# At most four indirect transfers in flight on GpSimd, and later places for the edge scans

## The chip, the cores and the metric

One core of a Trainium2 chip runs the whole program. Its engines are TensorE (PE), VectorE (DVE), ScalarE (ACT), GpSimd (POOL) and SyncE (SP); they work side by side and wait for each other by semaphores. Data moves between HBM and the on-chip memory (SBUF) by DMA: most transfers are issued by SP, those whose rows are picked by a list of indices by POOL. The metric is the device time of the program in microseconds, the median of several runs.

## The reference

The input is 16 images of 64 channels and 56 x 56 points. Three steps follow each other:

```python
h = _L0_tok_ref(x, ...)           # a gate over 3x3 patches: t * sigmoid(relu(t W1 + b1) W2 + b2), times W3
h = concatenate([cls_tok, h])     # 3137 tokens an image, 50176 nodes in all
h = h + _L0_attn_ref(layernorm(h), ...)   # a linear recurrence along an image's tokens
h = h + _L0_ffn_ref(layernorm(h), ..., edge_index)
```

The last step is a mixture of four experts whose weights come from a graph attention. The graph has 262144 drawn edges between the first 16384 nodes, and a loop at each node:

```python
e     = leaky_relu(a_src[src] + a_dst[dst])
e_max = segment_max(e, dst);  ee = exp(e - e_max[dst]);  denom = segment_sum(ee, dst)
agg   = segment_sum(h[src] * (ee / denom[dst]), dst) + b_gat
scores = layernorm(agg)...mean over heads;  g = softmax of the two best of four
out   = sum over experts of g[expert] * (gelu(x W1 + b1) W2 + b2)
```

What matters here is `h[src]`: one row of 24 numbers (96 bytes) has to be fetched for each of the 262144 edges, and the rows stand at random places.

## The kernel before

Each engine has its own program, written out in order, and no scheduler changes it.

**Front.** The images are worked off in 56 steps of two lanes (a loop over `s` on each engine). A step computes the gated patches, the recurrence and the projections of 8 image rows for each lane, and SP stores a table of node rows, `table`. In the meantime DVE sorts the edges by their end node and finds where each node's edges begin (`SEARCH_AT`, `PLACE_AT`), for which POOL gathers 128 blocks (L716). After that POOL scatters a value per node to its first edge (L726, 128 transfers, 118 of them before the first gather, 10 after the first chunk). Each transfer of these kinds takes one index for each of the 128 partitions.

**Edges.** The sorted edges lie on 128 partitions in 2048 columns. POOL gathers one column with one transfer, 128 rows of `table` (L745, 2048 transfers). A chunk has 128 columns (the last two have 96 and 32), 17 chunks in all, and the gathered rows go to one half of `ring`, in turn. When a chunk is there, DVE runs `scan(k)` over it (from L1537, its first instruction L1555), which makes running maxima and sums along the columns; ACT has a part of it (L1065). The result goes from `res` to `partial` in HBM (SP, L547), and `scan_used` tells POOL that the half of `ring` is free for chunk k + 2 (L743), and SP that it may store and load the next `raw` (L542). POOL's transfers of one kind count on one or two semaphores, and nobody waits for them before the consumer does.

**Where the scans stand.** `SCAN_AFTER_STEP` places scan k behind a front step on DVE, ACT and SP. `SCAN_AFTER_PAIR` places it behind a pair of the expert stage, which follows the front: 49 pairs of 2 x 512 tokens, 33 of nodes without edges and then 16 of nodes with edges. Scans without a place there come after all pairs. An engine that reaches a scan whose chunk isn't gathered waits there, with the later steps or pairs behind it.

**End.** After the last scan, POOL gathers the rows at which partitions meet (L749, L752), and then the last edge of each node, one transfer for 128 nodes (L759, 128 transfers in five batches). DVE makes the gates from them, and the expert outputs are weighted and stored.

Of the kernel before, what the change touches and what calls it, by code (L numbers as in the profile page):

```python
# [33 lines left out]
P = 128  # L34
# [84 lines left out]
RAW_AT = 30  # L119
PSUM_FROM = GRAPH_STEPS + 4  # L120
EARLY_STEPS = 17
SCAN_AFTER_STEP = {31: 0, 36: 1, 41: 2, 46: 3, 51: 4, 57: 5}
SCAN_AFTER_PAIR = {0: 6, 8: 7, 13: 8, 22: 9, 33: 10, 42: 11}


def turn_source(phase, back):
# [16 lines left out]
def build(nc, x, cls_tok, tokW1, tokb1, tokW2, tokb2, tokW3, tokb3, A_diag, Bmat, Cmat, Dvec, dtv,  # L143
# [12 lines left out]
    with ctx:  # L156
# [173 lines left out]
        def bank(n, k=1):  # L330
# [1 line left out]

        names = """consts pads_zero edges_in weights_in cls_ps cls_sb cls_in cls_st par_act par_dve wp1
            turned sorted_part half_turned upper_copied prev_ready prev_done prev_read keys_st samples_ready samples_read hist_done
            rowbase_in rowbase_done search_ready block_in searched starts_ready starts_st next_in ends_in place_f_ready
            place_turned place_ready own_in0 own_in1 rows_ready scattered zeroed arow_in
            x0 x1 x2 conv_done h1_done g_ps gate_done prod_done tok_done hT_done cent_done sq_done
            var_done std1_done u_done bu_done fin_read y_done co_done h2_done cent2_done sq2_done var2_done ln2_done
            std2_done xn_done tmH_done tmX_done tmH_out tmX_out tm_st0 tm_st1 front_over
            raw0 raw1 gath0 gath1 scan_used res_st0 res_st1 ex_in ex_done  # L340
            ends_ready endsT_done cin_ready exT_in exT_done cin_done fix_in fix_ex fix_exd fixed_ready fixed_st
            expert_in th_in g_sq g_std g_e g_ex gt_ready gt_st ffx0 ffx1 ff0 ff1 out0 out1 hid_done hh_done s_done yT_done
            y_done2 y_read y_copied yst0 yst1 yo_done rows_in nrow0 nrow1 node_used w_in w_ex
            yin0 yin1 yin2 yin3 yb_read
            halves_gated halves_summed halves_out""".split()
        S = {n: sem(n) for n in names}
# [1 line left out]
        own_in = [S["own_in0"], S["own_in1"]]  # L348
        tm_st = [S["tm_st0"], S["tm_st1"]]
        raws = [S["raw0"], S["raw1"]]  # L350
        gath = [S["gath0"], S["gath1"]]
        res_st = [S["res_st0"], S["res_st1"]]
        ffx = [S["ffx0"], S["ffx1"]]
        ff = [S["ff0"], S["ff1"]]
        ost = [S["out0"], S["out1"]]
        yst = [S["yst0"], S["yst1"]]
        nrows = [S["nrow0"], S["nrow1"]]
        yin = [S[f"yin{n}"] for n in range(4)]

        WEIGHT_LOADS = 44  # L360
# [7 lines left out]
        def node_count(n):  # L368

            return 16 * sum(b - a for a, b in NODE_BATCHES[n % 2:n + 1:2])  # L370

        def x_loads(s):

# [47 lines left out]
        def _(sp):  # L421
# [3 lines left out]
            n = [0]  # L425
# [127 lines left out]
            for s in range(NSTEP + 4):  # L553
                if s == SORT_AT:
                    sp.wait_ge(S["sorted_part"], 16)
                    d(keys_d.rearrange("(p a) b -> p (a b)", a=SAMPLES), keys[SORTED_IN]).then_inc(S["keys_st"], 16)
                j = stage(s, 4)
                if j is not None:
                    store_step(j)
                if j is not None and 0 < j < GRAPH_STEPS:  # L560
                    load_own(j - 1)
                if j == GRAPH_STEPS - 1:
                    load_own(j)
                    sp.sem_inc(S["rows_ready"], 1)
                if s + SLOTS < NSTEP:
                    sp.wait_ge(S["prod_done"], TILES * (s + 1))
                    load_rows(s + SLOTS)
                search_moves(s)
                if s == RAW_AT:
                    sp.wait_ge(S["scattered"], 16 * P)  # L570
# [96 lines left out]
        def _(pool):  # L667
# [42 lines left out]
            g.nop().then_inc(S["pads_zero"], 1)  # L710


            pool.wait_ge(S["keys_st"], 16)
            pool.wait_ge(S["search_ready"], 1)
            for k in range(P):
                g.indirect_dma_start(out=blocks[:, k, :], out_offset=None, in_=keys_d[:, :],  # L716
                                     in_offset=off(ap=place[:, k:k + 1], axis=0)).then_inc(S["block_in"], 16)
            pool.wait_ge(S["block_in"], 16 * P)
# [6 lines left out]
            def scatter(k):  # L725
                g.indirect_dma_start(out=adst_d, out_offset=off(ap=place[:, k:k + 1], axis=0),  # L726
                                     in_=own_a[:, k, :], in_offset=None).then_inc(S["scattered"], 16)

            for j in range(EARLY_STEPS):
                wait(pool, own_in[j % 2], own_count(j))  # L730
                for k in TILES_AFTER[j]:
                    scatter(k)
            pool.wait_ge(S["rows_ready"], 1)
            g.indirect_dma_start(out=arow[:, :], out_offset=None, in_=table[0:GRAPH_NODES, :],
                                 in_offset=off(ap=idx[:, 0:1], axis=0)).then_inc(S["arow_in"], 16)
            for k in range(SCHUNKS):
                if k == 1:
                    for j in range(EARLY_STEPS, GRAPH_STEPS):
                        wait(pool, own_in[j % 2], own_count(j))
                        for tile_k in TILES_AFTER[j]:  # L740
                            scatter(tile_k)
                if k >= 2:
                    pool.wait_ge(S["scan_used"], k - 1)  # L743
                for j in range(FROM[k], FROM[k] + SIZES[k]):
                    g.indirect_dma_start(out=ring[k % 2][:, j - FROM[k], :], out_offset=None, in_=table[0:GRAPH_NODES, :],  # L745
                                         in_offset=off(ap=src_i[:, j:j + 1], axis=0)).then_inc(gath[k % 2], 16)
            for q in range(2):
                pool.wait_ge(res_st[q], 16 * len(SIZES[q::2]))
            g.indirect_dma_start(out=fix[:, :], out_offset=None, in_=partial[0:EDGES, :],  # L749
# [5 lines left out]
            for n, (j0, j1) in enumerate(NODE_BATCHES):  # L755
                if n >= 2:
                    pool.wait_ge(S["node_used"], n - 1)
                for j in range(j0, j1):
                    g.indirect_dma_start(out=nrow[n % 2][:, j - j0, :], out_offset=None, in_=partial[:, :],  # L759
                                         in_offset=off(ap=ends_i[:, j:j + 1], axis=0)).then_inc(nrows[n % 2], 16)  # L760


        @block.tensor
# [439 lines left out]
        def _(dve):  # L1203
# [333 lines left out]
            def scan(k):  # L1537
                q = k % 2
                n = SIZES[k]
                dve.wait_ge(gath[q], gathered(k))  # L1540
                dve.wait_ge(raws[q], 16 * (k // 2 + 1))
                rv = ring[q][:, 0:n, :].rearrange("p c w -> p w c")
                ov = res[q][:, 0:n, :].rearrange("p c w -> p w c")
# [287 lines left out]
            for n, (k0, k1) in enumerate(NODE_BATCHES):  # L1831
                K = k1 - k0
                nr = nrow[n % 2][:, 0:K, :]
                ks_n = slice(k0, k1)
                T = th[:, 0:K, :]
                old, new, summed = sw[:, 0, 0:K, :], sw[:, 1, 0:K, :], msum[:, 0:K, :]

                def heads(t):
                    return t.rearrange("p k (h x) -> p k h x", x=EXPERTS)

                def wide(t):
                    return t.unsqueeze(3).broadcast_to([P, K, HEADS, EXPERTS])

                dve.wait_ge(nrows[n % 2], node_count(n))
# [67 lines left out]
```

## Time and profile before

| | us |
|---|---|
| median of 3 runs | 3990.62 |
| range of the runs | 3978.86 to 3998.08 |
| the profiled execution | 3998.08 |
| its span on the core | 3996.0 |
| POOL busy in the span | 2474.0 (62%) |
| DVE busy in the span | 2242.7 (56%) |
| PE busy in the span | 1936.6 (48%) |

The span runs from the core's first to its last instruction. A busy time is the sum of an engine's instructions; how it lies in time is told by slices, windows and timelines. Of an indirect transfer, POOL's busy time is the time in which the engine makes its descriptors; the data moves afterwards, and "landing" counts from the instruction's start until the semaphore has all its counts. Idle time "issue" is idle time for which the profile shows no releaser.

### The profile page before, as it was taken

The page shows a single profiled execution, that of the slowest core. Times are in us where ns is not written, and L with a number is a line of the kernel's source. Part 1 is how long each engine was busy: PE and PEld are TensorE (multiplying, and loading weights), DVE is VectorE, ACT ScalarE, POOL GpSimd, SP SyncE. Part 2 cuts the span into 40 slices and gives each one's busy share as a digit, 9 for nine tenths or more (in the row PEclk, how much of TensorE's full clock was granted, in tenths as well). Part 3 has the DMA queues.
Part 4 walks back from the last instruction along what each step waited for, and adds up shares of the span by engine and source line. Part 5 has one row for each costly group of instructions (what it writes and reads, how often), then busy time and mean ns, then how long its engine had stood idle before and what let it go on. Part 6 is the DMA issues. An engine that isn't in the chain of part 4 may idle for free.

```text
span 3996.0 us, 28035 instructions
## 1 busy us (share of the span) xinstructions
PE 1936.6 (48%) x7631; PEld 846.2 (21%) x7631; DVE 2242.7 (56%) x3946; ACT 1171.0 (29%) x1736; POOL 2474.0 (62%) x2473
## 2 busy tenths in 40 slices
PE   0442118989877668677671176073864600000034
PEld 0111113433322223222220032031321200000023
DVE  8889887888766676666766555143421020210355
ACT  0220005646544434344341154052553500000000
POOL 1000007747777777777777777777777777777673
PEclk9975559989989889888895698596977855555577
DMA  4110004544444434434413333132332411101134
GB/s 109 26 25 0 0 11 81 92 75 89 80 69 81 80 71 76 82 64 83 81 32 61 42 79 77 15 88 52 82 102 60 136 28 10 28 9 26 39 114 126
DMA packets 652064, 247.83 MB, mean 62 GB/s; under 512 B 552276, under 2 KB 632708, under 8 KB 649476
## 3 DMA queue, kind: packets, MB, share of 16 engines
q1 hardware_dynamic: 573988, 216.76, 22.9%
q0 software_dynamic: 77920, 29.29, 7.2%
q8 instruction: 62, 1.02, 0.1%
q14 instruction: 94, 0.77, 0.1%
HBM read 152.68 MB, written 91.71 MB: 61 GB/s over the span
## 4 chain that ended last, share of the span: by engine, by line
POOL 53%; issue 19%; PE 12%; DVE 9%; DVEq 5%; ACT 1%; DMA 0%; SPq 0%; POOLq 0%; ACTq 0%
POOL ring L745 51%; DVE res L1252 5%; DVEq L1254 5%; POOL ring L759 2%; PE ps L841 2%; PE ps L831 2%; PE ps L856 1%; PE ps L1006 1%; DVE res L1253 1%; PE ps L882 1%; PE ps L890 1%; PE ps L833 0%; PE ps L861 0%; PE ps L925 0%; PE ps L904 0%
## 5 line engine op out<-in xcount | busy, mean ns | idle before, releaser
L745 POOL DMA_INDIRECT ring<-table,src_i x2048 | 2028.0, 990 | 673.8 <-issue 673.8
L716 POOL DMA_INDIRECT ring<-keys_d,place x128 | 144.5, 1129 | 636.7 <-DVEq L1209 594.8
L1555 DVE TENSOR_TENSOR_SCAN ad<-ns,cad,raw 128x128 f32<-128x128 f32 (+2 forms) x68 | 26.6, 452 | 829.0 <-DMA ring<-table,src_i 829.0
L945 PE MATMUL ps<-arena 64*128 64x512 f32 x800 | 221.3, 676 | 497.4 <-ACT arena L1140 256.2
L841 PE MATMUL ps<-arena,w 64*128 64x448 f32 x896 | 251.2, 640 | 173.5 <-DVE arena L1598 110.9
L1065 ACT ACTIVATE ex<-ex 128x1024 f32<-128x1024 f32 (+2 forms) x17 | 17.1, 1006 | 920.4 <-DVE ex L1570 920.4
L992 PE MATMUL ps<-ident,ends 128*20 128x128 f32 x6 | 1.5, 418 | 579.9 <-DVEq L1787 579.9
L1140 ACT ACTIVATE arena<-ps,arena 128x1024 f32<-128x1024 f32 x200 | 213.2, 1115 | 127.2 <-PE ps L945 126.9
L856 PE MATMUL ps<-arena,w 128*64 128x448 f32 x896 | 216.4, 606 | 41.6 <-issue 41.6
L1598 DVE TENSOR_TENSOR arena<-arena,ps 128x448 f32<-128x448 f32 x297 | 172.2, 617 | 111.9 <-ACT ps L1059 111.8
L1059 ACT ACTIVATE ps<-ps,tb 128x448 f32<-128x448 f32 x297 | 169.6, 605 | 200.3 <-PE ps L841 180.4
L1612 DVE TENSOR_TENSOR_SCAN arena<-ps,carry,arena 128x448 f32<-128x448 f32 x122 | 130.7, 1131 | 163.8 <-ACT arena L1106 163.7
L1252 DVE TENSOR_TENSOR res<-res 128x512 f32<-128x512 f32 (+1 forms) x259 | 208.0, 803 | 13.2
L726 POOL DMA_INDIRECT adst_d<-res,place x128 | 151.6, 1185 | 95.0 <-DVEq L1534 53.5
L945 PEld LDWEIGHTS ps<-arena 64*128 64x128 f32 x800 | 75.2, 203 | 636.2 <-ACT arena L1140 268.0
L1758 DVE TENSOR_TENSOR arena<-ps,arena 128x1024 f32<-128x1024 f32 x68 | 83.3, 1225 | 222.1 <-PE ps L967 221.3
L1253 DVE TENSOR_TENSOR res<-res 128x512 f32<-128x512 f32 (+1 forms) x259 | 206.5, 797 | 0.0
L956 PE MATMUL ps<-arena 128*64 128x512 f32 x800 | 194.4, 607 | 0.0
L831 PE MATMUL ps<-arena,w 128*64 128x448 f32 x896 | 185.0, 555 | 0.0
L801 PE MATMUL ps<-ident,res 128*128 128x128 f32 x224 | 54.0, 422 | 243.2 <-DVE res L1275 193.2
L1147 ACT ACTIVATE arena<-ps,arena 128x512 f32<-128x512 f32 x200 | 126.6, 684 | 137.4 <-PE ps L956 137.2
L1059 ACT ACTIVATE arena<-ps,tb 128x448 f32<-128x448 f32 x207 | 121.4, 631 | 136.3 <-PE ps L841 110.9
(338 smaller groups left out, 3935.9 us busy)
## 6 DMA issues: line engine op xcount, KB each, us to landing
arena<-in_x SPq DMA_DIRECT2D x304, 110.0 KB
ring<-table,src_i POOLq DMA_INDIRECT x2048
partial<-res SPq DMA_DIRECT2D x15, 1536.0 KB, 6.0
arena<-in_x SPq DMA_DIRECT2D x160, 140.0 KB
outputs_d<-arena SPq DMA_DIRECT2D x32, 512.0 KB, 2.9
arena<-outputs_d SPq DMA_DIRECT2D x32, 512.0 KB, 4.9
arena<-xnT SPq DMA_DIRECT2D x100, 128.0 KB
arena<-h_tok SPq DMA_DIRECT2D x50, 256.0 KB
```

Of the source, the lines that this page charges most:

```text
L745: g.indirect_dma_start(out=ring[k % 2][:, j - FROM[k], :], out_offset=None, in_=table[0:GRAPH_NODES, :], in_offset=off(ap=src_i[:, j:j + 1 ...
L831: mm(o[lower_upper(z), :], w1[:, i, :], tap_view(s, 2 * i + z), start=i == 0, stop=False, skip_group_check=True)
L841: mm(bank(1 + (2 * i + z) % 3)[:, 0:CHUNK], w2[lower_upper(z), i * P:(i + 1) * P], h1[lower_upper(z), :], start=True, stop=True).then_inc( ...
L856: mm(bank(4)[lower_upper(z), 0:CHUNK], w3[:, i, :], prod[:, 2 * i + z, :], start=i == 0, stop=False, skip_group_check=True)
L945: m = mm(hid[ee % 2][:, z * NT:(z + 1) * NT], fw1[lower_upper(z), ee, :], xf[q][lower_upper(z), :], start=True, stop=True)
L956: m = mm(sy[lower_upper(h), t * NT:(t + 1) * NT], fw2[:, ee, :], hh[k % 2][:, z, ee, :], start=True, stop=True)
L1059: a(gate_of(s, t), bank(1 + t % 3)[:, 0:CHUNK], ACT.Sigmoid, bias=tb2[:, t // 2:t // 2 + 1])\
L1140: a(hh[k % 2][:, :, ee, :], hid[ee % 2].rearrange("p (z n) -> p z n", z=2), ACT.Gelu, bias=fb1[:, ee:ee + 1]).then_inc(S["hh_done"], 1)
L1252: v.tensor_tensor(d4[:, :, 0:halves], low, high2, ALU.min)
L1253: v.tensor_tensor(d4[:, :, halves:size], high, low2, ALU.max)
L1254: v.drain()
L1598: v.tensor_tensor(r3(prod[:, t, :]), tap_view(s, t), r3(gate_of(s, t)), ALU.mult)\
```

## The change

It has two parts.

**Holds.** Transfers of POOL are taken in groups of two, and the groups count on two semaphores in turn. Ahead of each group, from the third on, a new instruction waits until the group two before it has landed: `hold` is a `wait_ge` and a `nop` that is kept as an instruction of its own, so it stands in POOL's program as one semaphore instruction. It is put ahead of the search gathers (62 holds), the scatters (62), the edge gathers (1022, across chunk borders too) and the node gathers (62): 1208 holds. At most four such transfers are then in flight. The consumers wait for both semaphores of a pair in place of one.

**Places.** Scans 1 to 5 stand behind front steps 37, 43, 49, 54 and 59 in place of 36, 41, 46, 51 and 57; scans 8 to 10 behind pairs 20, 31 and 41 in place of 13, 22 and 33; scan 11, which stood behind pair 42, comes after all pairs. Scans 0, 6 and 7 stay. The number of steps, pairs, scans and transfers is the same.

```diff
-SCAN_AFTER_STEP = {31: 0, 36: 1, 41: 2, 46: 3, 51: 4, 57: 5}
-SCAN_AFTER_PAIR = {0: 6, 8: 7, 13: 8, 22: 9, 33: 10, 42: 11}
+SCAN_AFTER_STEP = {31: 0, 37: 1, 43: 2, 49: 3, 54: 4, 59: 5}
+SCAN_AFTER_PAIR = {0: 6, 8: 7, 20: 8, 31: 9, 41: 10}
+GROUP = 2
...
+            def hold(done, value):
+
+                pool.wait_ge(done, value)
+                g.nop(nofuse=True)
+
+            def group_landed(done, n):
+
+                if n % GROUP == 0 and n >= 2 * GROUP:
+                    m = n // GROUP
+                    hold(done[m % 2], 16 * GROUP * (m // 2))
+                return done[n // GROUP % 2]
...
+            def gather_group(k, i):
+
+                half = i // GROUP % 2
+                if i % GROUP == 0 and i >= 2 * GROUP:
+                    hold(gath[k % 2][half], (gathered(k) - 16 * SIZES[k]) // 2 + 16 * (i // GROUP // 2 * GROUP))
+                elif i % GROUP == 0 and k:
+                    hold(gath[1 - k % 2][half], gathered(k - 1) // 2)
+                return gath[k % 2][half]
...
             for k in range(P):
+                done = group_landed(search, k)
                 g.indirect_dma_start(out=blocks[:, k, :], out_offset=None, in_=keys_d[:, :],
-                                     in_offset=off(ap=place[:, k:k + 1], axis=0)).then_inc(S["block_in"], 16)
...
                 for j in range(FROM[k], FROM[k] + SIZES[k]):
+                    done = gather_group(k, j - FROM[k])
                     g.indirect_dma_start(out=ring[k % 2][:, j - FROM[k], :], out_offset=None, in_=table[0:GRAPH_NODES, :],
-                                         in_offset=off(ap=src_i[:, j:j + 1], axis=0)).then_inc(gath[k % 2], 16)
+                                         in_offset=off(ap=src_i[:, j:j + 1], axis=0)).then_inc(done, 16)
...
                 for j in range(j0, j1):
+                    done = node_group(n, j)
...
-                dve.wait_ge(gath[q], gathered(k))
+                for done in gath[q]:
+                    dve.wait_ge(done, gathered(k) // 2)
```

On POOL, before, at the border between chunks 1 and 2 of the edge gathers (`ring<-table,src_i`; the name in brackets is the semaphore that the transfer, or an instruction just ahead of it, waits for):

```order
L726 DMA adst_d<-res,place 262272x4 [waits own_in0]
L726 DMA adst_d<-res,place 262272x4 x3
L745 DMA ring<-table,src_i 128x24 x128
L745 DMA ring<-table,src_i 128x24 [waits scan_used]
L745 DMA ring<-table,src_i 128x24 x127
```

And now at the same border (before, the first two rows are the last scatters, behind chunk 0):

```order
L785 DMA ring<-table,src_i 128x24 [waits gath10]
L785 DMA ring<-table,src_i 128x24
L785 DMA ring<-table,src_i 128x24 [waits gath11]
L785 DMA ring<-table,src_i 128x24
L785 DMA ring<-table,src_i 128x24 [waits scan_used,gath10]
L785 DMA ring<-table,src_i 128x24
L785 DMA ring<-table,src_i 128x24 [waits gath11]
L785 DMA ring<-table,src_i 128x24
L785 DMA ring<-table,src_i 128x24 [waits gath00]
```

A run of 127 transfers with no wait has become groups of two with a wait ahead of each; `gath00` and `gath01` are the two semaphores of even chunks, `gath10` and `gath11` those of odd ones.

On SP, before, around the store of scan 1's result (`partial<-res1`; `arena<-in_x` are the image rows of a step to come, `table<-arena` the node rows of a step done):

```order
L481 DMA arena<-in_x 64x7x55
L486 DMA arena<-zrow 128x58
L487 DMA arena<-zrow 64x56
L477 DMA arena<-in_x 64x10x56
L478 DMA arena<-in_x 64x10x56
L479 DMA arena<-in_x 64x8x55
L480 DMA arena<-in_x 64x8x55
L481 DMA arena<-in_x 64x8x55
L547 DMA partial<-res1 128x3072
L542 DMA raw1<-adst_d 128x512
```

And now around the same store:

```order
L484 DMA arena<-in_x 64x8x55
L486 DMA arena<-zrow 128x58
L487 DMA arena<-zrow 64x56
L480 DMA arena<-in_x 64x10x56
L481 DMA arena<-in_x 64x10x56
L482 DMA arena<-in_x 64x8x55
L483 DMA arena<-in_x 64x8x55
L484 DMA arena<-in_x 64x8x55
L550 DMA partial<-res1 128x3072
L545 DMA raw1<-adst_d 128x512
```

The store and the load of `raw` behind it stand one front step later: other image rows are loaded ahead of them. The store of scan 3 stands three steps later in the same way.

## Rows read from the trace of the kernel before

**Rows 1.** Page, part 2: busy tenths of DVE and POOL in 40 slices.

```profile
DVE  8889887888766676666766555143421020210355
...
POOL 1000007747777777777777777777777777777673
```

**Rows 2.** Page, part 4: the chain that ended last.

```profile
POOL 53%; issue 19%; PE 12%; DVE 9%; DVEq 5%; ACT 1%; DMA 0%; SPq 0%; POOLq 0%; ACTq 0%
```

**Rows 3.** Page, part 5: L745; out<-in xcount, busy, mean ns, idle before.

```profile
L745 POOL DMA_INDIRECT ring<-table,src_i x2048 | 2028.0, 990 | 673.8 <-issue 673.8
```

**Rows 4.** L745: duration min/median/max ns, first and last start.

```profile
L745 POOL DMA_INDIRECT ring<-table,src_i x2048: 941/947/4421, 1030.4 to 3744.0; - x187
```

**Rows 5.** Timeline of POOL: start, us, engine line op, tiles, idle before.

```profile
2888.38 0.95 POOL L745 DMA_INDIRECT ring<-table,src_i  x1 [0.30 <-issue]
...
2893.91 0.95 POOL L745 DMA_INDIRECT ring<-table,src_i  x1 [3.15 <-issue]
```

**Rows 6.** Chain in order of time: start, us, what; the idle pieces.

```profile
1177.05 4.45 issue
...
3556.84 3.14 issue
```

**Rows 7.** Waits of DVE: waited for, us in total, times, longest.

```profile
DVE ad L1555 <- DMA ring<-table,src_i: 829.0, 10, 142.9
```

**Rows 8.** Stretch: PE, PEld, DVE, ACT, POOL busy us (instructions), clock, DMA.

```profile
2938.00:3400.00 462.00, 153.08 (x712) 68.73 (x712) 43.62 (x86) 129.78 (x152) 344.41 (x357) 0.67 0.27 71
```

**Rows 9.** Landing of L759 in 3770:3780, 3820:3830 and 3910:3920.

```profile
DMA to landing us min/median/max: 2.3/2.3/2.4
DMA to landing us min/median/max: 4.3/5.0/6.2
DMA to landing us min/median/max: 4.1/5.6/6.5
```

**Rows 10.** Landings over the whole span: L759, then L547.

```profile
DMA to landing us min/median/max: 2.2/2.4/6.9
...
DMA to landing us min/median/max: 2.3/6.0/6.3
```

**Rows 11.** Chain, 3766 to 3770: the handover from a landing.

```profile
3766.59 2.54 DMA partial<-fixed,idx
3769.13 0.26 issue
```

**Rows 12.** L748 of POOL's sequencer, and its engine's last edge gather.

```profile
L748 POOLq EVENT_SEMAPHORE  x1: 17/17/17, 3730.0 to 3730.0; - x1
...
3744.03 0.94 POOL L745 DMA_INDIRECT ring<-table,src_i  x1 [0.30 <-issue]
```

**Rows 13.** DVE's last step before the search, and POOL's first transfer.

```profile
607.00 0.23 DVE L1456 CAST place<-msg 128x128 int32<-128x128 f32 x1
...
608.14 1.41 POOL L716 DMA_INDIRECT ring<-keys_d,place  x1 [594.77 <-DVEq L1209]
```

**Rows 14.** DMA issues: count, KB each, median us to landing.

```profile
partial<-res SPq DMA_DIRECT2D x15, 1536.0 KB, 6.0
...
raw<-adst_d SPq DMA_DIRECT2D x15, 256.0 KB, 6.6
```

**Rows 15.** Waits of POOL, columns as in rows 7.

```profile
POOL arow L734 <- SPq L564: 0.3, 1, 0.3
```

**Rows 16.** Scans 0, 1 and 3 start on DVE; scan 3's store.

```profile
1297.71 1.61 DVE L1555 TENSOR_TENSOR_SCAN ad<-ns,cad,raw 128x128 f32<-128x128 f32 x4
...
1461.33 1.61 DVE L1555 TENSOR_TENSOR_SCAN ad<-ns,cad,raw 128x128 f32<-128x128 f32 x4
...
1785.59 1.61 DVE L1555 TENSOR_TENSOR_SCAN ad<-ns,cad,raw 128x128 f32<-128x128 f32 x4
...
1809.26 0.32 SPq L547 DMA_DIRECT2D partial<-res  x1
```

**Rows 17.** L745 from 1030.0 to 1895.5: five chunks and one transfer.

```profile
L745 POOL DMA_INDIRECT ring<-table,src_i x641: 941/947/4421, 1030.4 to 1895.0; - x161
```

More of the change, by code:

```diff
@@ L334, in build @@
             turned sorted_part half_turned upper_copied prev_ready prev_done prev_read keys_st samples_ready samples_read hist_done
-            rowbase_in rowbase_done search_ready block_in searched starts_ready starts_st next_in ends_in place_f_ready
-            place_turned place_ready own_in0 own_in1 rows_ready scattered zeroed arow_in
+            rowbase_in rowbase_done search_ready search0 search1 searched starts_ready starts_st next_in ends_in place_f_ready
+            place_turned place_ready own_in0 own_in1 rows_ready scattered0 scattered1 zeroed arow_in
             x0 x1 x2 conv_done h1_done g_ps gate_done prod_done tok_done hT_done cent_done sq_done
@@ L339, in build @@
             std2_done xn_done tmH_done tmX_done tmH_out tmX_out tm_st0 tm_st1 front_over
-            raw0 raw1 gath0 gath1 scan_used res_st0 res_st1 ex_in ex_done
+            raw0 raw1 gath00 gath01 gath10 gath11 scan_used res_st0 res_st1 ex_in ex_done
             ends_ready endsT_done cin_ready exT_in exT_done cin_done fix_in fix_ex fix_exd fixed_ready fixed_st
             expert_in th_in g_sq g_std g_e g_ex gt_ready gt_st ffx0 ffx1 ff0 ff1 out0 out1 hid_done hh_done s_done yT_done
-            y_done2 y_read y_copied yst0 yst1 yo_done rows_in nrow0 nrow1 node_used w_in w_ex
+            y_done2 y_read y_copied yst0 yst1 yo_done rows_in nrow00 nrow01 nrow10 nrow11 node_used w_in w_ex
             yin0 yin1 yin2 yin3 yb_read
@@ L350, in build @@
         raws = [S["raw0"], S["raw1"]]
-        gath = [S["gath0"], S["gath1"]]
+        gath = [[S["gath00"], S["gath01"]], [S["gath10"], S["gath11"]]]
+        search = [S["search0"], S["search1"]]
+        scattered = [S["scattered0"], S["scattered1"]]
         res_st = [S["res_st0"], S["res_st1"]]
@@ L356, in build @@
         yst = [S["yst0"], S["yst1"]]
-        nrows = [S["nrow0"], S["nrow1"]]
+        nrows = [[S["nrow00"], S["nrow01"]], [S["nrow10"], S["nrow11"]]]
         yin = [S[f"yin{n}"] for n in range(4)]
@@ L366, in build, with node_count @@
         off = bass.IndirectOffsetOnAxis
-        def node_count(n):
-            return 16 * sum(b - a for a, b in NODE_BATCHES[n % 2:n + 1:2])
+        def node_count(n, half, upto):
+            return 16 * sum(j // GROUP % 2 == half for a, b in NODE_BATCHES[n % 2:n + 1:2] for j in range(a, min(b, upto)))
         def x_loads(s):
@@ L569, in _ @@
                 if s == RAW_AT:
-                    sp.wait_ge(S["scattered"], 16 * P)
+                    for done in scattered:
+                        sp.wait_ge(done, 16 * P // 2)
                     load_raw(0)
@@ L710, in _, with node_group @@
             g.nop().then_inc(S["pads_zero"], 1)
+            def hold(done, value):
[6 more added lines that the diff above has]
+                return done[n // GROUP % 2]
+            def node_group(n, j):
+                half = j // GROUP % 2
+                if j % GROUP == 0:
+                    of = n if j - 2 * GROUP >= NODE_BATCHES[n][0] else n - 1
+                    if of >= 0:
+                        hold(nrows[of % 2][half], node_count(of, half, j - GROUP))
+                return nrows[n % 2][half]
+            def gather_group(k, i):
[5 more added lines that the diff above has]
+                return gath[k % 2][half]
             pool.wait_ge(S["keys_st"], 16)
@@ L715, in _ @@
             for k in range(P):
+                done = group_landed(search, k)
                 g.indirect_dma_start(out=blocks[:, k, :], out_offset=None, in_=keys_d[:, :],
-                                     in_offset=off(ap=place[:, k:k + 1], axis=0)).then_inc(S["block_in"], 16)
-            pool.wait_ge(S["block_in"], 16 * P)
+                                     in_offset=off(ap=place[:, k:k + 1], axis=0)).then_inc(done, 16)
+            for done in search:
+                pool.wait_ge(done, 16 * P // 2)
             g.nop().then_inc(S["searched"], 1)
@@ L723, in _, with scatter @@
             pool.wait_ge(S["zeroed"], 32)
-            def scatter(k):
+            def scatter(k, done):
                 g.indirect_dma_start(out=adst_d, out_offset=off(ap=place[:, k:k + 1], axis=0),
-                                     in_=own_a[:, k, :], in_offset=None).then_inc(S["scattered"], 16)
+                                     in_=own_a[:, k, :], in_offset=None).then_inc(done, 16)
+            n = 0
             for j in range(EARLY_STEPS):
@@ L731, in _ @@
                 for k in TILES_AFTER[j]:
-                    scatter(k)
+                    scatter(k, group_landed(scattered, n))
+                    n += 1
             pool.wait_ge(S["rows_ready"], 1)
@@ L740, in _ @@
                         for tile_k in TILES_AFTER[j]:
-                            scatter(tile_k)
+                            scatter(tile_k, group_landed(scattered, n))
+                            n += 1
                 if k >= 2:
@@ L758, in _ @@
                 for j in range(j0, j1):
+                    done = node_group(n, j)
                     g.indirect_dma_start(out=nrow[n % 2][:, j - j0, :], out_offset=None, in_=partial[:, :],
-                                         in_offset=off(ap=ends_i[:, j:j + 1], axis=0)).then_inc(nrows[n % 2], 16)
+                                         in_offset=off(ap=ends_i[:, j:j + 1], axis=0)).then_inc(done, 16)
         @block.tensor
@@ L1842, in wide @@
                     return t.unsqueeze(3).broadcast_to([P, K, HEADS, EXPERTS])
-                dve.wait_ge(nrows[n % 2], node_count(n))
+                for half in range(2):
+                    dve.wait_ge(nrows[n % 2][half], node_count(n, half, k1))
                 seq(lambda: v.tensor_tensor(new, nr[:, :, 0:HEADS], self_e[:, ks_n, :], ALU.max),
```

## The prediction

> **What bounds the kernel now.** I read the page's parts 1 and 2 first. No engine is busy for two thirds of the span, but POOL's slices stand at 7 tenths from the tenth to the thirty-seventh without a break, while DVE's are down to 0 to 2 from the thirtieth on, the two last excepted [rows 1]. The chain that ended last gives POOL 53% and "issue" 19% [rows 2]. The page's part 5 says what that 19% mostly is: all the idle time before the 2048 edge gathers, 673.8 us, is "issue", none is a wait for `scan_used` or for a landing [rows 3]. So POOL runs on its own from 1030.4 to 3745.0 us [rows 4]: a gather takes 0.95 us, 0.30 us lie between two [rows 5], and 2714.6 / 2048 = 1.325 us is the mean pace, some gathers being longer and 15 idle pieces of 3.1 to 5.4 us being in it, (3556.84 - 1177.05) / 14 = 170 us or 128 transfers apart [rows 5, 6]. DVE waits 829.0 us for gathers, ahead of 10 scans [rows 7], and is busy for 43.62 of the 462 us from 2938 to 3400 [rows 8]. What ends the kernel is the number of POOL's transfers times their pace, then about 250 us of end work. Any time added per transfer is paid 2048 times; DVE, PE and ACT have room in that stretch.
>
> **The change part by part.**
>
> *The hold at its normal cost.* A group starts after the last transfer of the group two before has landed. That transfer started three transfers earlier, 3 x 1.25 = 3.75 us at the undisturbed pace. It lands 2.3 to 2.4 us after its start where nothing disturbs it [rows 9, 10]. POOL's next transfer then starts 0.26 us after a landing, if it waits for it directly [rows 11]. That makes 2.66 us, so 1.09 us are to spare. Does the hold cost time of its own? POOL's sequencer passed a waiting instruction, 17 ns long, at 3730.0 while its engine went on with gathers until one that started at 3744.03 [rows 12]: 14 us at 1.25 us each, it runs about eleven transfers ahead, and a hold takes that lead down to four. The lower end is therefore 0. The upper end comes from POOL's first transfer of the search: DVE's last step before it ended at 607.23 and the transfer started at 608.14, with a separate waiting instruction ahead of it and nothing in the queue, 0.91 us [rows 13]. That is 0.65 us over the direct handover; paid in full on each of the 1146 holds outside the search it would be 745 us. At the usual landing even 2.35 + 0.91 = 3.26 us stay under 3.75, so the value lies near the lower end. A landing that takes half a microsecond more uses the slack up, and a hold that comes just behind one loses a little. I take 0.05 us a hold, 1146 x 0.05 = 57 us. This is the softest term.
>
> By the Trainium skill ("DMA: Bandwidth & Descriptors", Anatomy of one DMA) such a transfer costs about 2.0 us fixed plus bytes / 436e3, that is 2.03 us for 12 KB. By that alone no hold would ever wait and this term and the next would be 0; the rows above show 2.4 us as the median and 6.9 us as the longest.
>
> *Late landings in the edge gathers.* Before, a late landing cost POOL nothing. Now it stops POOL. When are they late? Each scan stores 1536 KB (landing 6.0 us in the median, 6.3 at most) and loads 256 KB of `raw` (6.6 us) at the same moment [rows 10, 14], on the same DMA engines. What that does to a gather of 12 KB is not shown for L745, whose landings have no row. The node gathers have them: beside loads of `outputs_d` they land in 5.0 to 5.6 us in the median and 6.2 to 6.9 at most [rows 9, 10]. With 6.5 us, a hold releases 6.5 + 0.26 = 6.76 us after the start, 3.0 us late; after that the queue is empty and all is landed. One such event for each of 16 stores among the gathers: 16 x 3.0 = 48 us. The bounds are 0 (a gather slips past the store) and 16 x (6.9 + 0.91 - 3.75) = 65 us.
>
> *Late landings in the node gathers.* Five of the eighteen stretches of 10 us between 3770 and 3950 have a median landing above 4 us, the two shown at 5.0 and 5.6 [rows 9]. At 5.0 us four transfers take 1.25 + 5.0 + 0.26 = 6.5 us in place of 5.0, 30% more: 50 us become 65, 15 us more, which the last gates and the output wait for. The bounds are 0 (DVE and PE have this time for other halves) and 20.
>
> *More instructions.* 1208 instructions are added to some 2435 transfers. The idle pieces of 3.15 us stand 128 transfers apart [rows 5, 6]. If that is 128 instructions of POOL's, 1208 / 128 = 9.4 more such pieces come, 9 x 3.2 = 29 us. If it belongs to the transfers and not to the instructions, none comes. I take 29, since before the change nearly every instruction was a transfer and the rows can't tell the two apart; the bounds are 0 and 29.
>
> The Trainium skill ("Runtime: NRT & Kernel Launch", Instruction fetch mechanics) has instructions fetched in blocks of 256, and the crossing "mostly hidden"; by that this term is 0. The rows have a gap at every 128, which isn't hidden, whatever it is.
>
> *The search and the scatters.* They have 124 holds. The search ends in a wait of DVE, and the scatters end just as SP gives the table free (POOL waits 0.3 us there [rows 15]), so what they lose moves the first gather too: their share of the small term, 62 x 0.05, is in the 57 us, and 62 x 0.05 = 3 us of the search stay under the rounding.
>
> *The moved scans.* They can only cost if POOL then waits for `scan_used`. Scan 0 starts at 1297.71, scan 1 at 1461.33, five steps later; a scan takes 1809.26 - 1785.59 = 23.7 us, so a step takes (163.6 - 23.7) / 5 = 28 us [rows 16]. The tightest place is scan 3, which moves by three steps, 84 us. Before, it ended at 1809.3, and POOL began chunk 5, which needs it, at 1895.0 [rows 16, 17]: 86 us of slack. At the old pace 2 us are left. At the new pace chunk 5 begins later by 5/16 of what the gathers lose, some 40 us, and the slack grows. So this costs nothing. On the other side, DVE's 829 us of waiting get shorter in the middle, and longer nowhere that ends the kernel. The pairs that stood behind scan 11 now run before it, in time in which DVE waits anyhow; the work behind the last scan is the same. I count 0, with bounds of -5 and +10. If the holds cost nothing at all, this edit has no cover left, and the same 2 us are its margin.
>
> **Sum.** 57 + 48 + 15 + 29 = 149 us, nearly all on POOL. The profiled execution took 3998.08 us (span 3996.0, so 2 us lie around it), and becomes 4147. The median of the runs is 7 us lower than the profiled one, so the forecast is 4140 us, 3.7% slower. With the bounds of all terms it could be anything from 3985 to 4860.
>
> **The rivals.**
>
> *The holds are covered and only real lateness counts.* For it: the sequencer's lead and 1.09 us of slack. Against: a waiting instruction ahead of every second transfer is something that this trace never has in a stream. Then 48 + 15 = 63 us, about 4055 us.
>
> *Nothing changes.* The landing of 2.4 us at a pace of 1.25 us means that only two are in flight most of the time, so a limit of four may do nothing: the change would not do what it says. Against: the store of each scan. 3990 to 4010 us.
>
> *The handover is exposed.* A hold takes the sequencer's lead away; if it needs its 0.91 us each time and this lies behind the previous transfer's end in place of beside it, each hold costs up to 0.65 us. With half of that on 1146 holds: 372 + 92 = 464 us, about 4455 us.
>
> *Faster.* POOL itself could pay now for having transfers without a bound in its queue: the 15 idle pieces of 3.2 us and more would be waits for room in the descriptors' memory, and gathers that take longer than 947 ns (mean 990 ns, up to 4421) would be the same on a small scale [rows 3, 4, 6]. Holding first would remove both: 19 x 3 = 57 us over all transfers, and 2048 x 0.043 = 88 us, together 145 us against the holds' 50. It decides from the point where these stalls are worth more than the late landings, and gives about 3900 us. For it: the pieces come at a fixed count. Against: they come when only two or three transfers are in flight, so a bound of four would not be what frees room.
>
> **How the numbers follow.** Forecast 0.55, with its own range of 4070 to 4230. Covered 0.20. Nothing 0.09. Exposed 0.08. Faster 0.08. A change of under 0.5%, about 20 us, can't be told from none. The first, second and fourth are slower: 0.83; same 0.09; faster 0.08. The range of 4020 to 4280 takes in the forecast and the covered case and leaves out the three others.
>
> **What would show it.** The waits of POOL should name a landing of `ring<-table,src_i` as the releaser of a few dozen gathers, with 2 to 3 us each, at the moments of the stores of `partial`. The page should have the span's growth between the first and the last L785 gather, about 130 us, with a mean duration near 990 ns still. The 3.2 us pieces should come about every 85 gathers if they count instructions, and every 128 if they count transfers. POOL must not wait for `scan_used`. If many gathers show 0.5 us or more between them in quiet stretches, such as 3400 to 3745, the handover is exposed; if the mean duration falls or the 3.2 us pieces are gone, the rival that ends faster is right. A POOL that waits for DVE in chunks 3 to 7 would mean that the moved scans were priced wrongly.

## The result: 3.0% slower

| | before | changed |
|---|---|---|
| median of the runs, us | 3987.2 (3978.86 to 3998.08) | 4109.21 (4102.31 to 4111.44) |
| span of the profiled execution, us | 3996.0 | 4107.1 |
| first edge gather to last, starts, us | 1030.4 to 3744.0 | 1026.1 to 3851.6 |
| idle before the edge gathers, us | 673.8 | 793.3 |

The ratio is 1.0303, with a 95% interval of 1.0284 to 1.0322. Of thirteen executions of the changed kernel on record, twelve lie between 4098.56 and 4115.84 us; one took 4758.51, counts as a slow run and is left out. The forecast was 4140 us, with a range of 4020 to 4280: 149 us more than the profiled execution of before, where the two medians differ by 122 and the two spans by 111.

Of the changed kernel: the chain that ended last and the page's row of the edge gathers (out<-in xcount, busy us, mean ns, idle before and its main releaser), then the columns of [rows 4] and of [rows 7]:

```profile
DMA 47%; POOL 15%; issue 13%; PE 10%; DVE 9%; DVEq 5%; ACT 1%; POOLq 0%; SPq 0%; ACTq 0%
...
L785 POOL DMA_INDIRECT ring<-table,src_i x2048 | 2020.3, 986 | 793.3 <-issue 440.6
...
L785 POOL DMA_INDIRECT ring<-table,src_i x2048: 938/944/5134, 1026.1 to 3851.6; - x187
...
DVE ad L1597 <- DMA ring<-table,src_i: 938.4, 11, 150.6
```

L785 is the edge gather that was L745. The chain now runs through landings of transfers where it ran through POOL's own instructions [rows 2]: POOL waits for its gathers to land. The stretch of the 2048 gathers has grown from 2714.6 to 2826.5 us (last start plus 0.95, less the first), which is as much as the span has grown: the first gather starts 4.3 us earlier, and what follows the last one takes 3.5 us more (254.6 against 251.1). The busy time has not grown, 2020.3 us against 2028.0. DVE waits 938.4 us in place of 829.0, so nothing on DVE, PE or ACT sets the end, as before.

POOL's waits, us in total, times and longest:

```profile
POOL ring L785 <- issue: 440.6, 1325, 3.7
POOL ring L785 <- DMA ring<-table,src_i: 352.7, 723, 5.0
...
POOL ring L800 <- DMA ring<-partial,ends_i: 26.7, 50, 3.2
```

Each gap holds the 0.305 us that lie between two transfers where nothing waits (38.7 us over 127 gaps of the node gathers in `e9_two_counts_only`, below). So of the 352.7 us the landings cost 352.7 - 723 x 0.305 = 132 us, and the other gaps, 440.6 - 1325 x 0.305 = 36 us, are 28 us of the idle pieces that come every 128 transfers and 8 us of short waits. Before, there were 673.8 - 2048 x 0.305 = 49 us of the pieces alone. The balance of the stretch is then 132 + 36 - 49 - 8 (busy time) = 111 us, against 112 read. The node gathers lose 26.7 - 50 x 0.305 = 11 us in the same way, of which the 3.5 us above are all that can reach the end. No wait of POOL for `scan_used` is among its waits.

A long wait, with what happened on SP (timelines: start, us, engine line op, tiles, idle before and its releaser):

```profile
2494.42 0.33 SPq L550 DMA_DIRECT2D partial<-res  x1
...
2494.37 0.94 POOL L785 DMA_INDIRECT ring<-table,src_i  x1 [0.30 <-issue]
...
2496.87 1.02 POOL L785 DMA_INDIRECT ring<-table,src_i  x1 [0.30 <-issue]
2502.46 0.94 POOL L785 DMA_INDIRECT ring<-table,src_i  x1 [4.57 <-DMA ring<-table,src_i]
```

SP issues the store of 1536 KB at the moment at which POOL starts a gather (2494.37). The hold ahead of the gather at 2502.46 waits for that one and the one ahead of it; it comes 8.09 us after the later of them, where 3.75 are normal. The timeline has 16 gaps of over 3 us that are named as waits for a landing, one behind each of 16 stores, of 4.3 us in the mean; without the usual 0.305 they are 63 us. The other 132 + 8 - 63 = 77 us (the 8 are named "issue" in this view) are 119 short waits with gaps of up to 2.9 us, all but one of them before 3150, where SP's other transfers are under way. That those transfers make the landings late is likely and not shown: no run takes them away.

No store slips past the gathers: ahead of 15 of the 16 long waits SP issues the store about 0.05 us after a gather has started, as at 2494.42 here, and it did so in the kernel before too. What ties the two together is open.

### The profile page after: what moved, and what is told of

It reads as the page before. It is cut to its first block, busy times and chain, and to the rows that moved or that the text cites. A ratio compares the mean times of both kernels' runs of the same rounds, so it can differ in the third digit from the quotient of the medians.

```text
span 4107.1 us, 29248 instructions
## 1 busy us (share of the span) xinstructions
PE 1929.5 (47%) x7631; PEld 843.2 (21%) x7631; DVE 2243.7 (55%) x3946; ACT 1168.6 (28%) x1734; POOL 2458.7 (60%) x2473
## 4 chain that ended last, share of the span: by engine, by line
DMA 47%; POOL 15%; issue 13%; PE 10%; DVE 9%; DVEq 5%; ACT 1%; POOLq 0%; SPq 0%; ACTq 0%
DMA ring<-table,src_i 44%; POOL ring L785 13%; DVE res L1293 5%; DVEq L1295 5%; DMA ring<-partial,ends_i 2%; PE ps L882 2%; PE ps L872 1%; PE ps L897 1%; PE ps L1047 1%; DVE res L1294 1%; POOL adst_d L762 1%; PE ps L923 1%; PE ps L931 0%; PE ps L874 0%; PE ps L842 0%
## 5 line engine op out<-in xcount | busy, mean ns | idle before, releaser
L785 POOL DMA_INDIRECT ring<-table,src_i x2048 | 2020.3, 986 | 793.3 <-issue 440.6
L1597 DVE TENSOR_TENSOR_SCAN ad<-ns,cad,raw 128x128 f32<-128x128 f32 (+2 forms) x68 | 26.5, 452 | 938.5 <-DMA ring<-table,src_i 938.4
L800 POOL DMA_INDIRECT ring<-partial,ends_i x128 | 132.1, 1032 | 54.1 <-DMA ring<-partial,ends_i 26.7
```

## The experiments

Each kernel ran on the same chip as runs of the kernel before, whose medians there lay between 3984.4 and 3986.5 us. Not all kernels ran on one chip, so across experiments the ratios are the safer comparison.

**Which part does it?** The first has the holds and the old places:

```diff
-SCAN_AFTER_STEP = {31: 0, 37: 1, 43: 2, 49: 3, 54: 4, 59: 5}
-SCAN_AFTER_PAIR = {0: 6, 8: 7, 20: 8, 31: 9, 41: 10}
+SCAN_AFTER_STEP = {31: 0, 36: 1, 41: 2, 46: 3, 51: 4, 57: 5}
+SCAN_AFTER_PAIR = {0: 6, 8: 7, 13: 8, 22: 9, 33: 10, 42: 11}
```

> The changed kernel with its holds, but with the scans at their old places. Theory (the holds cost it all, the places cost nothing): 4105 to 4115 us, as the changed kernel, with POOL waiting for landings as often as there and never for scan_used. Rival (the later places cost part of it, by a scan that frees the ring too late or by pairs and steps pushed behind): the time falls by 20 us or more, under 4090. Second rival (the later places save time once gathers are slower): over 4120.

Measured: 4109.9 us (4108.08 to 4116.01), ratio 1.0309, interval 1.0292 to 1.0326. With the holds in place the scans' places make no difference, and the 16 gaps of over 3 us are there too.

The second is the kernel before with the new places (the same edit, the other way round).

> The kernel before with the later places of the scans and no hold. Theory (the places have their cover in POOL's stream, 2 us of slack at chunk 5): 3985 to 3995 us. Rival (POOL comes to wait for scan_used of scan 3 or 4 in each of two or three chunks): 4000 to 4030 us, with a wait of POOL for DVE in chunks 3 to 7.

Measured: 3986.35 us (3979.81 to 3992.01), ratio 0.9994, interval 0.9983 to 1.0005. No difference in the time, but the rival's wait is there, once. POOL's waits and its timeline:

```profile
POOL ring L745 <- DVEq L1590: 6.6, 1, 6.6
...
1894.62 0.94 POOL L745 DMA_INDIRECT ring<-table,src_i  x1 [6.60 <-DVEq L1590]
```

This is chunk 5's first gather; L1590 ends scan 3. The prediction had 2 us of slack left at this very place, and the trace has 6.6 us of wait. So the place was right and the size was off by 9 us.

**Is it the waiting or the instructions?** Here each hold waits for a semaphore that has been full since the sort:

```diff
-                pool.wait_ge(done, value)
+                pool.wait_ge(S["keys_st"], 16)
                 g.nop(nofuse=True)
```

> The changed kernel in which each of the 1208 holds waits for a semaphore that is long satisfied, so the instructions are there and nothing is held. Theory (a waiting instruction that is satisfied costs POOL's stream nothing, the sequencer being ahead, and the 3.2 us pieces count transfers): 3985 to 3995 us, the pieces still 128 transfers apart. Prediction's own step (pieces count instructions, and 0.05 us a hold): +29 and up to +57, 4020 to 4075 us, pieces 85 transfers apart.

Measured: 3969.39 us (3967.76 to 3975.72), ratio 0.9958, interval 0.9944 to 0.9972. The 1208 instructions cost nothing at all, and the kernel is faster than before. Neither expectation had that. Its waits of POOL:

```profile
POOL ring L785 <- issue: 652.8, 2047, 3.2
...
POOL ring L785 <- DVEq L1632: 10.0, 1, 10.0
```

No landing is waited for. The scan's wait at chunk 5 is now 10.0 us, since POOL is earlier. The waits for landings are therefore worth at least 4109.21 - 3969.39 = 140 us, more than the whole slowdown, and something else in the change gives some 20 us back.

**How wide must the window be?** Groups of four let 8 transfers be in flight.

```diff
-GROUP = 2
+GROUP = 4
```

> The changed kernel with groups of four in place of two: 8 transfers in flight, half as many holds. Theory (what costs is the wait for late landings): a hold now has 6.25 us until the landing it waits for is due, so the 119 short waits of 0.1 to 3 us go (-78 us) and the 16 long ones shrink from 4 us to 1 or 1.5 (-40 us); 3995 to 4010 us. Rival (what costs is the hold as an instruction, whenever it comes): half of the holds leave half of the cost, 4050 us. Rival (a bound of any size costs, since POOL loses its lead): about 4100.

Measured: 3977.58 us (3972.69 to 3984.13), ratio 0.9977, interval 0.9967 to 0.9986. That is 17 us under the theory's lower end, by the same unknown 20 us. What the theory says of the waits can be read:

```profile
POOL ring L785 <- DMA ring<-table,src_i: 113.1, 354, 1.5
```

113.1 - 354 x 0.305 = 5 us are lost to landings in place of 132, and no wait is longer than 1.5 us. Both rivals (half the instructions, half the cost; any bound costs) fall.

The other direction is a window of two, `GROUP = 1`.

> The changed kernel with groups of one: two transfers in flight, a hold ahead of every one. It measures the handover from a landing to the next transfer in the stream. A transfer may start 2.35 us (landing) plus the handover h after the start of the one two before, so the pace is (2.35 + h) / 2. Theory (direct handover, h = 0.26): 1.31 us, little over the undisturbed 1.25, and with the late landings (16 of them 5.2 us long in place of 4, and many short ones) some 4250 us in all. Rival (the handover through a waiting instruction is exposed, h = 0.91): 1.63 us a transfer, 780 us more on the edge gathers, 4750 us or more.

Measured: 4976.32 us in its one run. In a stretch where no other engine has much to do, POOL's timeline reads:

```profile
3901.29 0.94 POOL L785 DMA_INDIRECT ring<-table,src_i  x1 [0.93 <-DMA ring<-table,src_i]
3902.54 0.94 POOL L785 DMA_INDIRECT ring<-table,src_i  x1 [0.30 <-issue]
3904.34 0.94 POOL L785 DMA_INDIRECT ring<-table,src_i  x1 [0.86 <-DMA ring<-table,src_i]
3905.59 0.94 POOL L785 DMA_INDIRECT ring<-table,src_i  x1 [0.30 <-issue]
3907.60 0.94 POOL L785 DMA_INDIRECT ring<-table,src_i  x1 [1.07 <-DMA ring<-table,src_i]
3908.85 0.94 POOL L785 DMA_INDIRECT ring<-table,src_i  x1 [0.30 <-issue]
3910.72 0.94 POOL L785 DMA_INDIRECT ring<-table,src_i  x1 [0.93 <-DMA ring<-table,src_i]
...
DMA to landing us min/median/max: 2.3/2.4/2.4
```

From 3901.29 to 3910.72 there are six transfers, 3.14 us for two. The last row is the landing of the node gathers in a quiet stretch of the same run, 2.4 us in the median (an edge gather has none of its own). A transfer starts 3.14 us after the one two before, so the handover through a hold takes 3.14 - 2.4 = 0.7 to 0.8 us: near the 0.91 of [rows 13], far from the 0.26 of [rows 11]. The mean pace over the stretch, (4678.3 - 1112.7) / 2047 = 1.74 us, is above the rival's 1.63, since late landings come on top. The rival holds here, for a window of two, and the theory's 4250 us is missed by 726. The handover is an estimate, since it takes the node gathers' landing for the edge gathers'. In a window of four it is covered at the usual landing, 2.4 + 0.75 = 3.15 against 3.75, but a landing that is only 0.6 us late already stops POOL.

**What makes the long waits?** The store of each scan is cut into eight, each of 16 columns:

```diff
-                d(partial_v[:, FROM[k] * RW:(FROM[k] + SIZES[k]) * RW],
-                  res[k % 2][:, 0:SIZES[k], :].rearrange("p a b -> p (a b)")).then_inc(res_st[k % 2], 16)
+                n = SIZES[k] // pieces(k)
+                for m in range(0, SIZES[k], n):
+                    d(partial_v[:, (FROM[k] + m) * RW:(FROM[k] + m + n) * RW],
+                      res[k % 2][:, m:m + n, :].rearrange("p a b -> p (a b)")).then_inc(res_st[k % 2], 16)
```

`pieces(k)` is 8, and 1 for the last chunk; those who wait for a store count its pieces (not shown here).

> The changed kernel with each scan's store of 1536 KB cut into 8 stores of 16 columns (16 rows' worth of 1.5 KB per partition in place of one run of 12 KB). Theory (the long waits of 4 us are gathers that stand behind the large pieces of the store on the DMA engines, which change between queues only at the end of a piece): with pieces an eighth as long the gather gets its turn earlier, the 16 long waits fall from 4 us to under 1.5 us, 4070 us or less. Rival (it is the amount of data, or the write side, that the gather waits for): the long waits stay at 4 us or grow, 4105 to 4125 us.

Measured: 4067.73 us (4061.93 to 4069.25), ratio 1.0202, interval 1.0186 to 1.0217, 41 us less than the changed kernel. At a store the timelines now read as follows; ahead of them stands POOL's wait for landings in the whole run:

```profile
POOL ring L795 <- DMA ring<-table,src_i: 303.6, 717, 3.9
...
2994.62 3.88 SPq L560 DMA_DIRECT2D partial<-res  x8
2998.55 0.44 SPq L553 DMA_DIRECT2D raw<-adst_d  x1
...
2999.57 0.94 POOL L795 DMA_INDIRECT ring<-table,src_i  x1 [0.30 <-issue]
3001.24 0.94 POOL L795 DMA_INDIRECT ring<-table,src_i  x1 [0.73 <-DMA ring<-table,src_i]
...
3004.22 0.94 POOL L795 DMA_INDIRECT ring<-table,src_i  x1 [0.79 <-DMA ring<-table,src_i]
```

The gap of 4 us has become two of 0.7 to 0.8 here, and one or two of up to 1.3 at other stores. Two waits of over 3 us for a landing are left among the edge gathers in place of 16, and all landings together cost 303.6 - 717 x 0.305 = 85 us in place of 132. The short waits have not become fewer. So it is shown that the long waits come with the stores as they were issued. What about the stores does it is not shown: the eight pieces are shorter, but SP also needs 3.88 us to issue them, so the data comes more slowly and the load of `raw` 4 us later. The run doesn't tell these apart.

**Where do the 20 us come from?** First the idle holds with the old places, so that chunk 5 doesn't wait:

> Holds that wait for what is long satisfied, one for two transfers, with the scans at their old places. The run before it, with the new places, was at 3969 us and had one wait of POOL for the ring of 9.95 us at chunk 5. Theory (satisfied waiting instructions in the stream shorten the idle piece that comes every 128 transfers from 3.2 to 2.0 us, and the wait at chunk 5 is the moved scan 3): the gain stays and the wait goes, 3955 to 3965 us, faster than both kernels. Rival (the gain came with the new places): 3985 us, as before.

Measured: 3963.51 us (3962.52 to 3967.29), ratio 0.9944, interval 0.9931 to 0.9958. The wait at chunk 5 is gone and with it 6 us. With one such instruction ahead of every transfer:

```diff
-GROUP = 2
+GROUP = 1
```

> The same with one satisfied waiting instruction ahead of every transfer in place of every second. Theory (the idle piece is shortened by the number of such instructions in the queue): it shrinks again, by another 1.2 us in each 128 transfers, 3935 to 3945 us. Rival (it is enough that such an instruction is there): same as with one for two, 3955 to 3965. Second rival (they cost sequencer time once there are as many as transfers): slower than the run with one for two.

Measured: 3965.41 us (3959.78 to 3969.39), ratio 0.9953, interval 0.9939 to 0.9966. The theory's further 1.2 us in each piece does not come: the pieces have a median of 2.0 us in both runs, so the number of instructions is of no account. Nor is it the length of the turns, since with `GROUP = 1` the transfers change their semaphore one by one. This left a second difference from the kernel before, which had been overlooked until then: the transfers count on two semaphores in turn. Two runs take one of the two things each. Two semaphores and no instruction (from the run with idle holds and old places):

```diff
             def hold(done, value):
 
-                pool.wait_ge(S["keys_st"], 16)
-                g.nop(nofuse=True)
+                return
```

> Old places of the scans; the transfers count on two semaphores in turn by groups of two, as in the changed kernel, but no hold stands in the stream. Theory A (the waiting instructions in the stream shorten the idle piece at every 128 transfers): the piece is 3.2 us again, 3983 to 3990 us. Theory B (the change of the semaphore does it, the instructions are idle): the piece stays at 2.0 us and the time at 3960 to 3968 us.

Measured: 3964.39 us (3957.89 to 3971.02), ratio 0.9947, interval 0.9933 to 0.9962.

One semaphore and the instructions, from the kernel before:

```diff
+            def idle(n):
+
+                if n % 2 == 0:
+                    pool.wait_ge(S["keys_st"], 16)
+                    g.nop(nofuse=True)
...
                 for j in range(FROM[k], FROM[k] + SIZES[k]):
+                    idle(j)
                     g.indirect_dma_start(out=ring[k % 2][:, j - FROM[k], :], out_offset=None, in_=table[0:GRAPH_NODES, :],
```

> The kernel before with one long satisfied waiting instruction ahead of every second transfer, and its single semaphores. Theory A (instructions): 3960 to 3968 us with idle pieces of 2.0 us. Theory B (semaphores): 3983 to 3990 us with pieces of 3.2 us.

Measured: 3987.44 us (3983.26 to 3991.02), ratio 1.0006, interval 0.9997 to 1.0015. Theory B holds in both. The idle before the gathers, and a gap at the same place (the 1522nd gather), first with two semaphores and then with one:

```profile
L784 POOL DMA_INDIRECT ring<-table,src_i x2048 | 2020.0, 986 | 654.7 <-issue 654.7
...
3036.10 0.94 POOL L784 DMA_INDIRECT ring<-table,src_i  x1 [1.98 <-issue]
```

```profile
L754 POOL DMA_INDIRECT ring<-table,src_i x2048 | 2022.7, 988 | 674.6 <-issue 674.6
...
3054.35 0.94 POOL L754 DMA_INDIRECT ring<-table,src_i  x1 [3.30 <-issue]
```

674.6 - 654.7 = 20 us of idle time in the edge gathers, 15 pieces of 1.3 us; single pieces go up to 4.1 us in the first run and 4.6 in the second. In both the pieces stand 128 transfers apart, with and without other instructions between the transfers, so they count transfers. Why a second semaphore takes 1.3 us off each is open; it is about the pace of one transfer, 1.25 us. Nor is the second semaphore enough by itself: in the window of two, where the transfers also change semaphores, the pieces at the same transfers are 2.9 to 3.7 us.

**Does anything beat these?** Groups of four with the old places keep a real bound of 8 in flight:

> Holds with groups of four (8 transfers in flight) and the scans at their old places. With the new places this was 3977.6 us, with one wait of POOL for the ring of 8 us at chunk 5. Theory (that wait is scan 3, three steps late): it goes, 3967 to 3973 us. Rival (the wait at chunk 5 has to do with the holds): it stays, 3976 to 3980.

Measured: 3965.11 us (3962.0 to 3969.41), ratio 0.9951, interval 0.9937 to 0.9964. The wait at chunk 5 is gone, so it was scan 3's, and the bound of 8 costs nothing that can be measured. The last run has idle holds, old places and the cut stores:

> The fastest so far (satisfied waiting instructions, old places, 3963.5 us) with the scans' stores cut into 8. Theory (a late landing costs nothing where nothing waits for it): same within 5 us. Rival (the gathers' longer descriptor times, 84 us over all, come from the large stores): 10 us or more faster.

Measured: 3961.71 us (3959.28 to 3964.42), ratio 0.9944, interval 0.9928 to 0.9959. That is the same as without the cut stores: what is late costs nothing where nobody waits for it. Of the last six kernels, all but the one with single semaphores are 0.5 to 0.6% faster than the kernel before and 3.5% faster than the changed one. The simplest is the one that changes nothing but the semaphores.

## Why the prediction was right, and where it wasn't

The mechanism and the direction were right: POOL's stream sets the time, a hold for a late landing stops it, and the stores of the scans make the longest of these waits, 63 of some 140 us. The sum of 149 us for 122 us is closer than its terms.

| term | forecast | measured |
|---|---|---|
| holds at the usual landing ("the softest term") | 57 | 0 for the instruction; about 77 in short waits |
| late landings at the 16 stores | 48 | 63 |
| node gathers | 15 | 11 |
| more instructions | 29 | 0 |
| two semaphores in place of one | not seen | -20 |
| moved scans | 0 | 0 with holds; without, nothing in the kernel before and +6 with idle holds |

*The holds at their normal cost.* The prediction had the value at which the handover through a hold is covered, 2.35 + 0.91 = 3.26 us against 3.75, and the window of two puts it at 0.7 to 0.8 us, so that holds up: an instruction with nothing to wait for costs 0. The step that failed is the price of the landings that are a little late. The 0.05 us a hold were a guess from no row, and the 1.09 us of slack beside them counted the handover of 0.26 us, which is not that of a hold; it is 0.6. The 119 short waits cost 0.65 us each and 77 us in all in the edge gathers, where the term of 57 was for all of POOL. In its mechanism the result is thus nearer to the rival that only real lateness counts, whose 48 us for the edge gathers were 140.

*Late landings at the stores.* The same 0.26 us stands in the 3.0 us of a long wait. With the handover measured it would be 6.5 + 0.75 - 3.75 = 3.5 us, nearer to the 4.0 us measured (63 / 16); the rest would be a landing of 7 us, which no row shows for an edge gather. The upper end of 65 us for this term did hold, by 2 us.

*Node gathers, search and scatters.* The node gathers' holds waited 11 us beyond the usual, as forecast, but what follows the edge gathers grew by 3.5 us only. The holds of the search lost 20.7 - 31 x 0.305 = 11 us where the prediction had 3 (POOL's waits for `ring<-keys_d,place`), and this did not move the first edge gather as it said: it starts at 1026.1 us against 1030.4, and between 1021 and 1031 us in the runs with idle holds.

*More instructions.* Here the step failed outright: "I take 29". The pieces count transfers. The gap of the changed kernel that answers to [rows 5] is at the same gather as before, with some 820 holds ahead of it by then (124 of the search and the scatters, and 696 of the 1393 gathers):

```profile
2981.44 0.94 POOL L785 DMA_INDIRECT ring<-table,src_i  x1 [1.97 <-issue]
```

The Trainium skill ("Runtime: NRT & Kernel Launch", Instruction fetch mechanics) has the crossing of an instruction block "mostly hidden"; with 1208 more instructions and no time more, this case agrees, and the gap that had been set against that sentence was something else.

*The semaphores.* The text ahead of the prediction names the alternation as a part of the change, and the prediction put it at nothing without a word. This is the step that is missing. Its rival "faster" pointed at the right gaps (the 3.2 us pieces, 57 us if they went) and at the wrong cause (a bound in flight): they shrink as much with no bound at all (654.7 us idle in `e9_two_counts_only`).

*The moved scans.* The margin of 2 us at chunk 5 was computed from a step of 28 us, averaged between scans 0 and 1. Without the holds it was short by 9 us, though the time did not show it (3986.35 us); with the holds the slack grew, as said.

*The landing by the page.* By "DMA: Bandwidth & Descriptors" of the Trainium skill (Anatomy of one DMA) a gather would land in 2.03 us, and a window of four would never wait. The usual landing of 2.4 us comes near it. But a transfer in the company of a store of 1536 KB landed so late that POOL stood still for 4 us, so here the measurement decides against the page's figure as a bound.

That the total came so near is luck in part, for errors cancelled: 29 us too much for instructions and 20 us not subtracted on one side, some 30 us too little for waits on the other. The range was wide enough for either.

## What to carry to other kernels

A bound on transfers in flight is priced by the landings that are late, not by the usual one: with four in flight each large store stopped the stream for 4 us, and 119 smaller delays cost more than those 16 together; with eight in flight all waits of the edge gathers for landings came to 5 us. A waiting instruction whose semaphore is already full is free on an engine whose sequencer runs ahead; the same instruction in a window too small costs the handover each time. And when a change touches how transfers are counted, the count is a part of the change to be tried alone, since here it was the only part that gained.

## What the runs showed of the hardware

- A stream of indirect transfers from POOL has an idle piece every 128 transfers, whatever instructions lie between them: 3.2 to 3.3 us in the median when all of a chunk count on one semaphore, 2.0 us when they count on two in turn, by ones, twos or fours (20 us over 2048 transfers), and 3.3 us again with two in turn and only two in flight. The cause is open.
- From the landing of an indirect transfer to the start of the next, 0.26 us passed where the transfer itself waited, and an estimated 0.7 to 0.8 us where a separate instruction ahead of it waited (3.14 us for two transfers less a landing of 2.4).
- 1208 waiting instructions with nothing to wait for changed the time by nothing measurable (0.9944 of the kernel before with them, 0.9947 without).
- Where a 12 KB gather started with a 1536 KB store of SP, the third transfer behind it came 8.1 us later in a window of four. With eight stores of 192 KB in its place the waits of over 3 us for a landing fell from 16 to 2.
